# Four graph layers in one launch: the order of the calls in the pipelined loop, on five engines

### What does this kernel compute?

```python
h = jnp.maximum(_layernorm(x, axis=-1), 0.0)
x = x + _L0_gnn_ref(h, adj, ...)   # q k^T times adj, divided by the row norm, times v
h = jnp.maximum(_layernorm(x, axis=-1), 0.0)
x = x + _L1_gnn_ref(h, adj, ...)   # softmax attention, 8 heads of 32, masked by adj, output projection
h = jnp.maximum(_layernorm(x, axis=-1), 0.0)
x = x + _L2_gnn_ref(h, ..., adj)   # graph attention: softmax(leaky_relu(s1 + s2) * adj) @ h, then elu
h = jnp.maximum(_layernorm(x, axis=-1), 0.0)
x = x + _L3_gnn_ref(h, adj, adj, L3_gnn_b)  # relu(A + C - A + b), the largest over the nodes
```

### Which lines change?

The lists of calls of all five engines are reordered. No call is added or taken away, and no function is touched. Some calls cross the edge between two iterations, so their group index changes by one: on ScalarE `layer0(g1, 0)` and `softmax2(g5, 0)` at the start become `layer0(g0, 0)` and `softmax2(g4, 0)` at the end. The core of the diff:

```diff
 # SP
-                spill_queries(g2, 0)
                 stack_keys(g2, 0)
+                turn0(g0, 0)
                 stack_queries(g2, 0)
+                turn0(g0, 1)
                 spill_keys(g2, 1)
-                turn0(g0, 0)
-                turn0(g0, 1)
+                load(i.ahead(1), 0)
+                stack_keys(g2, 1)
+                spill_queries(g2, 1)
+                stack_queries(g2, 1)
                 turn1(g1, 0)
                 turn1(g1, 1)
-                spill_queries(g2, 1)
-                stack_keys(g2, 1)
-                stack_queries(g2, 1)
-                load(i.ahead(1), 0)
                 turn2(g3, 0)
+                turn2(g3, 1)
                 store(g5, 0)
                 spill_keys(g1, 0)
-                turn2(g3, 1)
+                spill_queries(g1, 0)
...
 # PE
+                weigh_values(g3, 0)
+                turn_probs(g3, 3)
                 layer2(g4, 1)
+
+                scores(g3, 7)
                 layer0(g1, 7)
...
+
+                scores(g2, 2)
                 layer2(g4, 5)
-
-                scores(g2, 2)
                 layer0(g0, 2)
                 project_out(g3, 1)
                 layer2(g4, 6)
-                turn_probs(g2, 0)
+                values(g2, 1)
                 layer0(g0, 3)
                 layer2(g4, 7)
 
                 scores(g2, 3)
+                turn_probs(g2, 0)
+                layer0(g0, 4)
+
+                scores(g2, 4)
                 keys(g1, 0)
-                layer0(g0, 4)
+                layer0(g0, 5)
+                keys(g1, 1)
                 turn_probs(g2, 1)
-
-                scores(g2, 4)
+                layer3(g4, 0)
+
+                scores(g2, 5)
                 queries(g1, 0)
-                keys(g1, 1)
-                layer3(g4, 0)
-
-                scores(g2, 5)
-                layer0(g0, 5)
+                layer3(g4, 1)
                 turn_probs(g2, 2)
-                layer3(g4, 1)
+                layer0(g0, 6)
 
                 scores(g2, 6)
-                layer0(g0, 6)
                 layer2(g3, 0)
-                weigh_values(g2, 0)
-                turn_probs(g2, 3)
...
 # ACT
+                attention_out(g4, 1)
                 norm1(g2, 0)
-                layer0(g1, 0)
-                softmax2(g5, 0)
-                attention_out(g4, 1)
+                layer0(g1, 1)
 
                 exps(g3, 0)
-                layer0(g1, 1)
+                layer2(g5, 5)
+                values(g3, 0)
...
                 exps(g3, 7)
                 layer2(g4, 4)
+                probs_out(g3, 6)
                 queries(g2, 1)
-                probs_out(g3, 6)
+                layer0(g0, 0)
+                softmax2(g4, 0)
...
 # DVE
                 elu(g5, 1)
+                values(g3, 1)
+
+                maxima(g3, 4)
+                norm0(g0, 0)
+                invert_sums(g3, 2)
+                invert_sums(g3, 3)
                 keys(g2, 0)
-                values(g3, 1)
-
-                maxima(g3, 4)
-                invert_sums(g3, 2)
-                norm0(g0, 0)
-                invert_sums(g3, 3)
+                layer3(g5, 0)
+                layer0(g1, 5)
                 probs_out(g3, 1)
-                layer3(g5, 0)
...
 # POOL
+                normalise_probs(g3, 2)
+                invert_norm(g1, 0)
+
                 normalise_probs(g3, 3)
-                invert_norm(g1, 0)
...
                 normalise_probs(g3, 7)
                 negate_max2(g4, 0)
+                norm1(g1, 0)
+                bias(g2, 0)
                 split1(g1, 0)
                 split1(g1, 1)
...
```

More of the change, by code:

```diff
@@ L638, in iteration @@
                 g0, g1, g2, g3, g4, g5 = (i.ahead(-lag) for lag in range(LAST + 1))
+                weigh_values(g3, 0)
+                turn_probs(g3, 3)
                 layer2(g4, 1)
+                scores(g3, 7)
                 layer0(g1, 7)
+                layer2(g4, 2)
+                turn_probs(g3, 4)
                 weigh_values(g3, 1)
-                layer2(g4, 2)
-                scores(g3, 7)
-                turn_probs(g3, 4)
                 layer2(g4, 3)
+                turn_probs(g3, 5)
                 queries(g2, 1)
                 layer2(g4, 4)
-                turn_probs(g3, 5)
-                values(g2, 0)
+                scores(g2, 0)
                 turn_probs(g3, 6)
-                scores(g2, 0)
                 layer0(g0, 0)
                 turn_probs(g3, 7)
+                scores(g2, 1)
                 weigh_values(g3, 2)
-                scores(g2, 1)
                 weigh_values(g3, 3)
-                values(g2, 1)
+                values(g2, 0)
                 layer0(g0, 1)
                 project_out(g3, 0)
+                scores(g2, 2)
                 layer2(g4, 5)
-                scores(g2, 2)
                 layer0(g0, 2)
@@ L673, in iteration @@
                 scores(g2, 3)
+                turn_probs(g2, 0)
+                layer0(g0, 4)
+                scores(g2, 4)
                 keys(g1, 0)
-                layer0(g0, 4)
+                layer0(g0, 5)
+                keys(g1, 1)
                 turn_probs(g2, 1)
-                scores(g2, 4)
-                queries(g1, 0)
-                keys(g1, 1)
                 layer3(g4, 0)
                 scores(g2, 5)
-                layer0(g0, 5)
+                queries(g1, 0)
+                layer3(g4, 1)
                 turn_probs(g2, 2)
-                layer3(g4, 1)
+                layer0(g0, 6)
                 scores(g2, 6)
-                layer0(g0, 6)
                 layer2(g3, 0)
-                weigh_values(g2, 0)
-                turn_probs(g2, 3)
             iterations(iteration)
@@ L865, in iteration @@
                 g0, g1, g2, g3, g4, g5 = (i.ahead(-lag) for lag in range(LAST + 1))
+                attention_out(g4, 1)
                 norm1(g2, 0)
-                layer0(g1, 0)
-                softmax2(g5, 0)
-                attention_out(g4, 1)
+                layer0(g1, 1)
                 exps(g3, 0)
-                layer0(g1, 1)
+                layer2(g5, 5)
+                values(g3, 0)
                 exps(g3, 1)
-                layer2(g5, 5)
+                layer2(g5, 6)
                 exps(g3, 2)
-                layer2(g5, 6)
-                values(g3, 0)
-                probs_out(g3, 0)
                 layer0(g1, 3)
@@ L883, in iteration @@
                 norm2(g4, 0)
-                keys(g2, 0)
+                probs_out(g3, 0)
                 layer0(g1, 4)
                 exps(g3, 3)
+                keys(g2, 0)
                 norm3(g5, 0)
+                exps(g3, 4)
+                norm0(g0, 0)
                 queries(g2, 0)
-                exps(g3, 4)
+                probs_out(g3, 2)
                 keys(g2, 1)
-                probs_out(g3, 2)
-                norm0(g0, 0)
                 layer2(g4, 0)
@@ L901, in iteration @@
                 layer2(g4, 2)
+                probs_out(g3, 4)
                 attention_out(g3, 0)
-                probs_out(g3, 4)
                 layer2(g4, 3)
@@ L1213, in iteration @@
                 elu(g5, 1)
-                keys(g2, 0)
                 values(g3, 1)
                 maxima(g3, 4)
+                norm0(g0, 0)
                 invert_sums(g3, 2)
-                norm0(g0, 0)
                 invert_sums(g3, 3)
+                keys(g2, 0)
+                layer3(g5, 0)
+                layer0(g1, 5)
                 probs_out(g3, 1)
-                layer3(g5, 0)
                 maxima(g3, 5)
+                invert_sums(g3, 4)
+                layer3(g5, 1)
                 queries(g2, 0)
-                layer0(g1, 5)
-                layer3(g5, 1)
-                invert_sums(g3, 4)
                 maxima(g3, 6)
                 layer0(g1, 6)
-                probs_out(g3, 3)
                 keys(g2, 1)
                 invert_sums(g3, 5)
+                probs_out(g3, 3)
                 layer0(g1, 7)
+                maxima(g3, 7)
                 invert_sums(g3, 6)
-                maxima(g3, 7)
+                norm1(g1, 0)
+                probs_out(g3, 5)
                 attention_out(g3, 0)
-                norm1(g1, 0)
                 invert_sums(g3, 7)
-                probs_out(g3, 5)
+                maxima(g2, 0)
                 layer2(g4, 0)
-                maxima(g2, 0)
                 probs_out(g3, 7)
+                layer0(g0, 0)
                 queries(g2, 1)
-                layer0(g0, 0)
                 maxima(g2, 1)
@@ L1252, in iteration @@
                 weights2(g4, 0)
-                invert_sums(g2, 0)
                 layer0(g0, 1)
@@ L1257, in iteration @@
                 maxima(g2, 2)
+                invert_sums(g2, 0)
                 layer0(g0, 2)
@@ L1413, in iteration @@
                 normalise_probs(g3, 5)
+                normalise_probs(g3, 6)
                 true_s(g4, 0)
-                normalise_probs(g3, 6)
-                norm1(g1, 0)
```

(8 more changed lines are left out.)

### Where does the old version spend its time?

One profiled execution on the slowest core, in us unless ns is written; L12 is line 12 of the kernel. 1 busy time (PEld: TensorE's weight loads), 2 busy tenths in 40 slices (PEclk: granted clock), 3 DMA queues, 4 the chain that ended last, 5 costly groups with the idle time before them and its releaser, 6 DMA issues.

```text
span 1320.6 us, 33599 instructions
## 1 busy us (share of the span) xinstructions
PE 1174.1 (89%) x10263; PEld 842.4 (64%) x10263; DVE 1104.9 (84%) x4729; ACT 1112.8 (84%) x3673; POOL 981.3 (74%) x1260
## 2 busy tenths in 40 slices
PE   4489999999999999999999999999999999997653
PEld 2256766676676776666666776666666766665421
DVE  3457899999999999999999999999999989987642
ACT  3258999999999999999999999999999989988732
POOL 2357788888888888888888888888888888866521
PEclk7599999999999999999999999999999999999875
DMA  4254555566556565566555565566555565544210
GB/s 125 48 136 122 144 140 130 132 160 160 139 135 136 138 157 133 133 157 160 143 131 141 133 155 139 129 157 160 146 133 140 129 158 129 133 128 129 65 33 32
DMA packets 314211, 172.54 MB, mean 131 GB/s; under 512 B 213296, under 2 KB 297520, under 8 KB 314032
## 3 DMA queue, kind: packets, MB, share of 16 engines
q1 hardware_dynamic: 314032, 170.39, 51.2%
HBM read 69.67 MB, written 50.33 MB: 91 GB/s over the span
## 4 chain that ended last, share of the span: by engine, by line
ACT 35%; PE 35%; DVE 11%; issue 10%; POOL 6%; DMA 2%; SPq 0%; POOLq 0%; ACTq 0%; DVEq 0%
PE R L488 18%; ACT h L715 15%; ACT probs L790 9%; PE PT L573 4%; PE R L626 4%; PE O L488 3%; ACT att L825 3%; DVE att2b L1152 3%; ACT hp L703 2%; POOL rstd L1285 2%; POOL h_part_high L1299 2%; DVE attT_low L1116 2%; PE R L621 1%; DMA hT_low<-h_part_low 1%; ACT q L709 1%
## 5 line engine op out<-in xcount | busy, mean ns | idle before, releaser
L790 ACT ACTIVATE probs<-scores,negmax 128x128 f32<-128x128 f32 x1024 | 398.8, 398 | 47.5 <-DVE negmax L1097 47.4
L1379 POOL TENSOR_TENSOR probs<-probs,rsums 128x512 f32<-128x512 f32 x256 | 267.9, 1047 | 44.2 <-DVE rsums L1107 44.2
L715 ACT ACTIVATE h<-x,shift,rstd 128x256 f32<-128x256 f32 x512 | 265.8, 593 | 32.7 <-POOL shift L1287 32.7
L1097 DVE CUSTOM_DVE_ANT_0 scores<-S,mask 128x128 f32<-128x128 f32 x1024 | 234.6, 286 | 7.6 <-PE S L564 2.9
L1301 POOL TENSOR_TENSOR h_part_low<-h,h_part_high 128x1024 f16<-128x1024 f32 x96 | 205.2, 2138 | 5.5 <-issue 0.2
L790 ACT ACTIVATION_READ_ACCUMULATOR probs<-scores,negmax 128x1 f32 x1024 | 201.9, 197 | 0.0
L1010 DVE BATCH_NORM_STATS2 stats<-x 128x6 f32<-128x256 f32 x512 | 185.2, 415 | 9.5 <-DMA x<-in_x 5.0
L1299 POOL CAST h_part_high<-h 128x1024 f16<-128x1024 f32 x96 | 99.6, 1038 | 92.7 <-ACT h L715 92.7
L573 PE MATMUL PT<-ident,probs 128*128 128x128 f32 x1024 | 158.0, 277 | 6.1 <-POOL probs L1379 3.2
L573 PEld LDWEIGHTS PT<-ident,probs 128*128 128x128 f32 x1024 | 119.5, 144 | 24.8 <-issue 10.8
L1285 POOL TENSOR_TENSOR rstd<-veps,minus_half 128x4 f32<-128x4 f32 x128 | 129.5, 1012 | 0.0
(11 more groups left out here) (178 smaller groups left out, 3592.2 us busy)
## 6 DMA issues: line engine op xcount, KB each, us to landing
k_stack<-k_spill SPq DMA_DIRECT2D x192, 128.0 KB, 2.8
q_stack<-q_spill SPq DMA_DIRECT2D x192, 128.0 KB, 2.9
x<-in_x SPq DMA_DIRECT2D x32, 512.0 KB, 4.3
k_spill<-k SPq DMA_DIRECT2D x64, 256.0 KB, 3.2
q_spill<-q SPq DMA_DIRECT2D x64, 256.0 KB, 2.3
out<-x SPq DMA_DIRECT2D x32, 512.0 KB, 3.2
hT_high<-h_part_high SPq DMA_TRANSPOSE x96, 3.2
hT_low<-h_part_low SPq DMA_TRANSPOSE x96, 3.1
```

Of the source, the lines that this page charges most:

```text
L715: activation(h[n][:, b, :], x[:, b, :], ACT.Relu, bias=shift[n][:, b:b + 1], scale=rstd[n][:, b:b + 1]).then_inc(h_ready[n].sem, 1)
L790: last = activation(probs[:, u % 4, h, :], scores1[:, u % 2, h, :], ACT.Exp, scale=-1.0, bias=negmax[:, u, h:h + 1], accum_out=sums[:, u, ...
L1097: last = v.tensor_tensor_reduce(scores1[:, u % 2, h, :], S.tensor[:, h * N:(h + 1) * N], mask1[:], -1.0, BIG, ALU.add, ALU.min, negmax[:, ...
L1379: p.tensor_tensor(probs[:, u % 4, :, :], probs[:, u % 4, :, :], rsums[:, u, :].unsqueeze(2).to_broadcast([P, HQ, N]), ALU.mult)\
```

### How long did it take before?

| what | before |
| --- | --- |
| time, median of 3 | 1319.92 us (1317.09 to 1321.1) |
| time of the profiled execution | 1322.61 us |
| span of its profile | 1320.6 us |
| PE busy | 1174.1 us (89%) |
| ACT busy | 1112.8 us (84%) |
| DVE busy | 1104.9 us (84%) |
| POOL busy | 981.3 us (74%) |
| granted PE clock, mean | 0.959 |

### Did it help?

New time over old: 1.0534, so slower.

| what | before | after |
| --- | --- | --- |
| time, median | 1319.58 us | 1388.13 us |
| time of the profiled execution | 1322.61 us | 1384.67 us |
| span of its profile | 1320.6 us | 1382.7 us |
| PE busy in it | 1174.1 us | 1194.7 us |
| DVE busy in it | 1104.9 us | 1133.9 us |

The change made the kernel slower: the ratio after to before is 1.0534, with a 95% interval of 1.0498 to 1.0569.

The account below looks back on a forecast made before the run. No single engine was taken to bound the 37.09 us iteration, with 1.43 us of PE idle time mostly in two waits. Removing both would give 1274 us; counting half, 24 us over 32 iterations, gave 1296 us, range 1272 to 1332 us.

Parts of the forecast that it names:

- What bounds the kernel before: Steady loop: no single engine sets the 37.09 us iteration; the PE idles about 1.43 us of it, nearly all in two waits.
- The two waits to be removed: PE waits in each iteration, for the drained keys (0.82 us) and `att2b` (0.65 us); the change acts on both.
- The wait of the layer 1 queries for the drained keys: PE before `queries`: more calls after `keys(g1, 0)` give DVE's drain longer; 0.82 us an iteration at stake.
- The wait for `att2b`: PE before layer 2 attention transposes: softmax ahead of layer 1 normalisation (2.07 us) can ready `att2b` sooner; 0.65 us an iteration.
- Half of the gain was to stay: Loop: removing one wait opens others, so about half counts, 0.75 us in each of 32 iterations, 24 us.
- The rival that was named: Layer 1 normalisation's transposes reach `keys(g1, 0)` late, 0.5 us an iteration uncovered: 1336 us; no own chance, slower overall 0.24.

### Why was the prediction wrong: one wait was traded for a lock, the others for new waits?

The prediction was 1296 us, in a range of 1272 to 1332 us. The kernel took 1388.13 us, 68.6 us more than before.

**The main cause.** In the new order three things moved to the same moment: VectorE's four `att2b` instructions, which finish the layer 2 attention weights, and on GpSimd the bias addition (2.36 us) with the layer 1 split of h behind it (1.08 us for its high part and 2.12 us for its low part). ScalarE's layer 1 normalisation, which releases the split, now runs behind the layer 2 softmax. An `att2b` instruction, with both inputs in SBUF, stood still while one of these GpSimd instructions ran. Without GpSimd an `att2b` instruction took 0.35 us; beside the split's low part one took 2.28 us. In 12 of 31 iterations the group came so late against the split that it took over 4 us, the PE stood for 2.1 us or more in front of the transposes that read it, and the iteration lasted 40.6 us in the mean instead of 37.5 us: 12 times 3.1 is 37 us. With nothing but the bias addition moved to an earlier, idle place on GpSimd, the changed kernel took 1347.45 us, 40.7 us less, and no group took over 1.95 us. That is 59% of the loss. The loop alone became 41.3 us shorter by it, of the 55.5 us that the change had added there; the filling of the pipeline became 6.1 us longer. In the kernel before, the bias addition alone put ahead of the split lengthened the group from 2.04 to 2.35 us and the time from 1319.44 to 1329.6 us.

The Trainium skill, in "SBUF — State Buffer", section "SBUF: two separate sides", has VectorE and GpSimd share one port pair under an exclusive lock, which counts for a VectorE instruction with two SBUF inputs against a GpSimd instruction that reads SBUF; the loser "fully blocks". The trace agrees: 0.35 us free, 2.28 us beside the split's low part, and 0.69 us as ever for an instruction with one input in PSUM. It does not agree for every GpSimd instruction that reads SBUF: in the kernel before, the second instruction of `elu`, `x<-e_z,x`, has both inputs in SBUF too and took 0.69 us beside the 128x4 `rstd` of 1.02 us, as without a neighbour. There the measurement decides.

**What bounds the kernel before** was read rightly: an iteration of 37.09 us and 1.43 us of PE idle time in it, nearly all in two waits.

**The two waits to be removed.** The wait of the layer 1 queries for the drained keys went altogether, as foreseen. The wait for `att2b` went in the short iterations, as foreseen. The prediction let `att2b` be ready sooner because the layer 2 softmax moved ahead of the layer 1 normalisation. That was the step that failed: it put no price on the normalisation's follow-up on GpSimd, which then runs beside `att2b`, and that price was the 40.7 us above. The profile of before held a sign of it: `att2b` took 0.56 us an instruction beside GpSimd's last residual in the loop and 0.35 us in the emptying, where GpSimd was idle.

**Half of the gain was to stay**, 0.75 us in each of 32 iterations. This term failed too: nothing stayed. With the lock's long stalls gone, the kernel was still 28 us slower than before. In the profiled executions the span was 26.9 us longer, 12.7 us of it in the filling, which the prediction did not count, and 14.2 us in the loop. The PE then waited between 200 and 1160 us for the query transfer (20.1 us), in front of the projections (9.4 us), for the last layer's normalisation (8.4 us) and for the normalised probabilities (6.6 us), 44.5 us against the 38.1 us of the two old waits. So the two waits did go, but the new order opened others that took more; the 6.4 us more are under half of what the loop was longer. For the wait for the queries the order of the calls suggests two reasons: the first queries are projected later and the first scores come sooner, so that the way through DRAM in between no longer hides, and SyncE puts a transpose ahead of the queries' transfer. With that transfer put first alone the kernel took 1361.91 us: its wait went from 20.6 to 1.1 us, but the transposes of the next group's first layer then came late, with 18.9 us of PE wait instead of 1.3 us, and the gain came with fewer long `att2b` groups, seven instead of twelve. With both moves it took 1338.56 us.

**The rival that was named.** Late transposes in front of the keys, 0.5 us an iteration, 1336 us. That wait came, and in about that size: 11.4 us in front of the keys' projection between 200 and 1160 us, 22 times 0.52 us. But that is about a fifth of the loss, and its reason is another than the late normalisation: SyncE waited 164.8 us there for the PE before it could issue a transpose, 30.0 us before. `values(g2, 1)`, the last reader of the buffer that the transposes overwrite, had moved back on the PE: in one iteration the split was done at 661.98 us, the last product of `values` at 669.37 us, and the transpose was issued at 669.40 us. Moving `values` alone was not tried. The stall of `att2b` was in neither the sum nor the rival.

**What stays open.** The last 19 us. In its profiled execution the changed kernel with both moves has a filling 9.2 us longer than before and a loop 11.4 us longer; which calls make the filling longer was not tried, and neither was what the shorter stalls of another VectorE instruction cost, which the last section shows.

### What carries over to other kernels?

When calls are laid out anew from measured durations, a duration is not a property of the call alone: an `att2b` instruction, with two SBUF inputs, took from 0.35 to 2.28 us here, by what ran on GpSimd beside it. Before such a list is trusted, look where these instructions fall against GpSimd's long ones, and keep the pair apart or let it meet short pieces. Where a period of one length turns into two, compare a long and a short iteration instruction by instruction; and a wait removed from an engine that is 96% busy is a gain only as far as no other wait takes its place: here 38.1 us of waits went, and even without the long stalls 44.5 us came.

### What did the runs show of the hardware that was not expected?

Windows of after, right behind the PE's idle time of 2.14 us and a little later: length, busy us (instructions) by engine, granted clock, DMA.

```profile
662.72:666.12 3.40, 3.40 (x30) 3.15 (x29) 2.90 (x14) 2.61 (x10) 0.95 (x1) 0.50 0.00 0
666.20:669.60 3.40, 3.40 (x29) 2.95 (x28) 2.39 (x9) 1.50 (x6) 2.26 (x8) 1.00 0.02 5
```

After a stall of 2.14 us the granted clock of TensorE was 0.50, that is 1.2 GHz, in a stretch in which it was busy throughout, and then 1.00, 2.4 GHz, again. Six of the first ten long iterations have such a stretch; they lasted 41.2 us in the mean, the four without one 40.6 us. So by this estimate from ten iterations the clock costs some 0.6 us where it falls, and the stall itself the most.

In these rows the lock acts by whole instructions. Of four VectorE instructions one right behind the other, a few slip through in a gap between two GpSimd instructions, and the next stands for the whole of the following one: 0.25 us of difference in when GpSimd's bias addition ended (0.22 against 0.47 us behind the group's start) decided between 1.95 us and 4.12 us.

The lock does not follow from a GpSimd instruction's length alone, and it holds GpSimd up too. The second instruction of `elu`, again with two SBUF inputs, in the kernel before beside `rstd`, and in the changed kernel beside `squares` (`relsq`):

```profile
605.71 1.02 POOL L1285 TENSOR_TENSOR rstd<-veps,minus_half 128x4 f32<-128x4 f32 x1
...
605.79 0.69 DVE L1172 SCALAR_TENSOR_TENSOR x<-e_z,x 128x512 f32<-128x512 f32 x1
```

```profile
706.70 0.66 POOL L1278 TENSOR_SCALAR veps<-mv 128x4 f32<-128x4 f32 x1
...
709.85 1.04 POOL L1362 TENSOR_TENSOR relsq<-relT 128x512 f32<-128x512 f32 x1
...
710.33 1.10 DVE L1172 SCALAR_TENSOR_TENSOR x<-e_z,x 128x512 f32<-128x512 f32 x1
```

In the kernel before it took 0.69 us all 64 times. In the changed kernel it took 1.10 us 21 times, each time behind `squares`. And `veps`, a GpSimd instruction of 0.20 us, took 0.65 us 21 times, each time when it started while this instruction ran on VectorE. With both moves this is still so, 20 times each; what it costs was not tried.
